# Weighing an expert result on ScalarE and splitting the output stores three to one

## The diff under test

For the early tiles ScalarE multiplies the second result by its probability in place in `yin`, one activation per tile: three tiles after the SiLU of tile 21, three after that of tile 22, then the other nine. VectorE keeps the product and sum of the first result tile by tile, and adds the weighed second results of a whole piece (two or three tiles) with one `tensor_tensor`. `fin_ready` counts pieces now, not tiles; spans 0 and 1 are both stored once three pieces are done. SyncE issues the stores of time steps 0 to 2, ScalarE those of time step 3.

```diff
+    FIRST_PIECES = [(2 * n, 2 * n + 2) for n in range(EARLY_SPANS[1][1] // 2)]
+    PIECES_DONE = {span: len(FIRST_PIECES) + max(n - 1, 0) for n, span in enumerate(EARLY_SPANS)}
...
             def store_early(span):
-                eng.wait_ge(S.fin_ready, span[1])
+                eng.wait_ge(S.fin_ready, PIECES_DONE[span])
                 store_steps(eng, *span, steps)
...
-            store_results(sp, range(0, STEPS // 2))
+            store_results(sp, range(0, STEPS - 1))
...
             act.wait_ge(S.hid_ready, NT)
+            def weigh_second(span):
+                act.wait_ge(yin_loaded[span], 16)
+                for k in range(*span):
+                    act.activation(yin[:, k, 1, :], yin[:, k, 1, :], ACT.Identity, scale=prob[:, k, 1:2]).then_inc(S.second_weighed, 1)
+
             for k in range(EARLY, TILES):
                 shared_silu(k)
-            store_results(act, range(STEPS // 2, STEPS))
+                if k >= TILES - 2:
+                    weigh_second(EARLY_SPANS[k - TILES + 2])
+            for span in EARLY_SPANS[2:]:
+                weigh_second(span)
+            store_results(act, range(STEPS - 1, STEPS))
...
                 for k in range(k0, k1):
                     dve.scalar_tensor_tensor(out=h2_all[:, k, :], in0=yin[:, k, 0, :], scalar=prob[:, k, 0:1], in1=h2_all[:, k, :],
                                              op0=ALU.mult, op1=ALU.add).then_inc(S.mid_ready, 1)
-                for k in range(k0, k1):
-                    dve.wait_ge(S.mid_ready, k + 1)
-                    dve.scalar_tensor_tensor(out=h2_all[:, k, :], in0=yin[:, k, 1, :], scalar=prob[:, k, 1:2], in1=h2_all[:, k, :],
-                                             op0=ALU.mult, op1=ALU.add).then_inc(S.fin_ready, 1)
+                dve.wait_ge(S.mid_ready, k1)
+                dve.wait_ge(S.second_weighed, k1)
+                dve.tensor_tensor(h2_all[:, k0:k1, :], yin[:, k0:k1, 1, :], h2_all[:, k0:k1, :], ALU.add).then_inc(S.fin_ready, 1)
...
-                    combine(lead, lead + 2)
+                    combine(*FIRST_PIECES[lead // 2])
```

More of the change, by code:

```diff
@@ L232, in audio_tower_kernel @@
                  "sup_done sact_ready shid_ready sout_done sadded up_done act_ready hid_ready w_placed out_done yo_ready "
-                 "xgT_done xgT_copied mid_ready fin_ready weigh_ready mixed late_fin").split()
+                 "xgT_done xgT_copied mid_ready second_weighed fin_ready weigh_ready mixed late_fin").split()
         S = type("S", (), {n: sem(n) for n in names})
```

## The program it belongs to

```python
h = tok_ref(x, W, b)                               # (32, 92, 128)
h = h + attn_ref(layernorm(h), init_states, A, B, C, D)
xt = layernorm(h).reshape(-1, 128)
shared = silu(xt @ sw1) * (xt @ sw3) @ sw2
scores = xt @ gate_w.T
_, idx = top_k(scores + biases, 2)
topv, _ = top_k(scores, 2)
p = sigmoid(topv); p = p / sum(p)
y = einsum('eth,ehd->etd', silu(xt @ w1[e]) * (xt @ w3[e]), w2)
out = h + comb(p, one_hot(idx)) @ y + shared
```

## Where the time went without the edit

| what | us |
|---|---|
| median of 3 runs | 232.63 (232.37 to 232.85) |
| profiled execution, its own time | 233.43 |
| its span in the trace | 231.7 |
| PE busy | 212.8 (92%) |
| DVE busy | 171.8 (74%) |
| ACT busy | 115.1 (50%) |
| POOL busy | 99.9 (43%) |

### Its profile

How to read it: one execution, slowest core, us unless ns; L and a number is a source line. 1 busy time by engine, 2 the same in 40 slices (tenths; PEclk the granted TensorE clock), 3 DMA queues, 4 the chain that set the end, 5 groups by cost and what they waited for, 6 DMA issues and landing times.

```text
span 231.7 us, 6167 instructions
## 1 busy us (share of the span) xinstructions
PE 212.8 (92%) x1841; PEld 207.5 (90%) x1841; DVE 171.8 (74%) x779; ACT 115.1 (50%) x418; POOL 99.9 (43%) x122
## 2 busy tenths in 40 slices
PE   1889999999999999896999799999999999999970
PEld 1789999999999999884999699999999999989860
DVE  0467798989898988787796577777777777752692
ACT  2334555546464646545723156777755555553200
POOL 5000025545554454557600056666666666663000
PEclk9999999999999999999799999999999999999999
DMA  4499893010101011111312333333323331101995
GB/s 127 89 212 219 257 326 94 28 47 23 50 25 43 31 41 35 44 36 53 100 56 47 80 87 102 85 98 83 104 81 95 86 97 48 48 26 45 321 288 135
DMA packets 37217, 22.54 MB, mean 97 GB/s; under 512 B 16485, under 2 KB 35567, under 8 KB 37184
## 3 DMA queue, kind: packets, MB, share of 16 engines
q1 hardware_dynamic: 31712, 14.82, 24.5%
q0 software_dynamic: 3168, 6.13, 7.9%
q10 hardware_dynamic: 2304, 1.19, 1.8%
HBM read 13.88 MB, written 8.70 MB: 97 GB/s over the span
## 4 chain that ended last, share of the span: by engine, by line
PE 48%; issue 18%; POOL 16%; DMA 6%; DVE 4%; SPq 4%; ACT 1%; DVEq 0%; POOLq 0%
POOL results L413 16%; PE tok_ps L513 9%; PE y_ps L463 5%; PE V_ps L486 5%; PE V_ps L488 4%; DMA xin<-results 4%; PE V_ps L453 3%; PE xtok_ps L477 2%; PE V_ps L494 2%; PE y_ps L464 2%; PE xsT_ps L471 2%; SPq L316 2%; PE V_ps L543 2%; PE xtok_ps L555 2%; PE tok_ps L543 2%
## 5 line engine op out<-in xcount | busy, mean ns | idle before, releaser
L408 POOL DMA_INDIRECT routed<-send,slot_all x46 | 44.7, 971 | 66.4 <-ACT send L697 31.3
L413 POOL DMA_INDIRECT results<-yo,xg x53 | 52.0, 982 | 43.5 <-issue 24.0
L954 DVE COPY w_now<-w_all 128x768 f32 x53 | 38.9, 735 | 0.3 <-issue 0.3
L599 PE MATMUL tok_ps<-xgT,w_now 128*128 128x128 f32 x216 | 28.7, 276 | 0.3 <-ACT xgT L646 0.3
L646 ACT ACTIVATE XT<-V_ps 128x128 f32<-128x128 f32 x46 | 12.7, 277 | 32.5 <-PE V_ps L453 23.7
L599 PE MATMUL y_ps<-xgT,w_now 128*128 128x128 f32 x208 | 27.5, 275 | 0.0
L513 PE MATMUL tok_ps<-wT,xT 128*128 128x128 f32 x184 | 26.5, 289 | 0.3 <-DVE h_all L790 0.3
L599 PEld LDWEIGHTS tok_ps<-xgT,w_now 128*128 128x128 f32 x216 | 26.3, 192 | 0.5 <-ACT xgT L646 0.5
L599 PEld LDWEIGHTS y_ps<-xgT,w_now 128*128 128x128 f32 x208 | 25.3, 192 | 0.0
L513 PEld LDWEIGHTS tok_ps<-wT,xT 128*128 128x128 f32 x184 | 23.2, 198 | 0.4 <-issue 0.4
L766 DVE TENSOR_TENSOR hid<-act_h,tok_ps 128x256 f32<-128x256 f32 x31 | 13.1, 421 | 11.9 <-ACT act_h L732 10.2
(11 more groups left out here) (170 smaller groups left out, 519.6 us busy)
## 6 DMA issues: line engine op xcount, KB each, us to landing
xg<-routed SPq DMA_DIRECT2D x53, 66.0 KB, 1.9
xin<-in_x_dram SPq DMA_DIRECT2D x16, 128.0 KB, 3.2
w_all<-in_L_ffn_w_dram SPq DMA_DIRECT2D x2, 1024.0 KB, 7.7
xin<-results SPq DMA_DIRECT2D x5, 384.0 KB, 6.9
w_all<-in_L_ffn_w_dram SPq DMA_DIRECT2D x2, 512.0 KB, 10.1
xin<-results SPq DMA_DIRECT2D x2, 512.0 KB, 8.6
results<-yo,xg POOLq DMA_INDIRECT x53, 2.3
routed<-send,slot_all POOLq DMA_INDIRECT x46, 2.3
```

What stands on the lines that cost most here:

```text
L408: pool.indirect_dma_start(out=routed, out_offset=bass.IndirectOffsetOnAxis(ap=slot_all[:, k, j:j + 1], axis=0), in_=send[:, k, j, :], in_o ...
L413: pool.indirect_dma_start(out=results, out_offset=bass.IndirectOffsetOnAxis(ap=xg[:, k % XR, D:D + 1].bitcast(I32), axis=0), in_=yo[:, k % ...
L599: ins = pe.matmul(up_ps[t.index % 2][:, q * P:(q + 1) * P], w_now[:, t.index % 3, q * P:(q + 1) * P], xgT[:, t.index % 4, :], start=True, ...
L954: dve.tensor_copy(w_now[:, k % 3, :], w_all[:, bass.ds(expert(k, words), 1), :].rearrange("p a h -> p (a h)")).then_inc(S.w_placed, 1)
```

## A guess before measuring

SyncE's chain of output stores was taken to end last: third piece done at 221.8 us, plus 0.1, 9.9 us for 21 issues and 2.2 us landing gives a 234.0 us span; expected time 235.0 us, range 233.5 to 237.0 us.

## Timing with the edit

Slower: a run takes 1.8% more time than it did.

| | before | changed |
|---|---|---|
| median of 10 runs, us | 232.65 (232.00 to 234.18) | 236.98 (235.90 to 238.07) |
| profiled execution, its own time | 233.43 | 235.21 |
| its span | 231.7 | 233.5 |
| DVE busy, ACT busy | 171.8, 115.1 | 170.4, 119.8 |

The ratio is 1.0182, with a 95% interval of 1.0150 to 1.0214: the change makes the kernel slower by 1.5 to 2.1%.

What follows compares the result with a forecast made beforehand.

Steps and rivals of the forecast that it cites:

- long issue: Output stores before the change: one issue of 2.03 us; whether it comes back was left open, adding 1.6 us if so.
- The terms of the sum: SyncE's store chain: 21 issues at 0.47 us, 9.9 us from 221.8 + 0.1 us, plus 2.2 us landing: span 234.0 us.
- The way to the other side: Output stores: long issue disappears, SyncE's issues take 0.32 us, stores end by 228.6 us, about 231.8 us timed; faster 0.05.

## Review

### Why the prediction was right, and where its size was off

- **The main cause.** The forecast was that the output stores set the end, and that SyncE, with 21 stores issued one after another from a later start, would end later. That is what happened. Counted from the first load of the experts' results, SyncE ends issuing after 15.9 us in the kernel before (14 stores, 8.7 us from their first) and after 19.6 us in the changed kernel (21 stores, 9.9 us from a first at 9.7 us), in profiles of each without a long issue. That is 3.6 us more (19.58 less 15.94); the last landing is 0.3 us shorter, and the tail, which is the span from that load to the end, goes from 18.0 to 21.3 us. VectorE is done 14.8 us after that load in the one and 15.0 in the other: the computation didn't move the end by itself.
- **That it is the number of issues.** With all 28 stores on SyncE the tail grew by another 3.4 us over the changed kernel's first profile, 0.48 us for each of seven more issues (by 2.9 us over the profile of the same job, which held an issue of 1.10 us), and the kernel took 240.94 us beside 236.52 us for the changed one. With two groups of stores merged, so the same bytes in three issues fewer on SyncE, the tail shrank from 21.5 to 20.0 us, and no issue of the larger stores took over 0.47 us.
- **That the start counts.** The forecast had the first add wait for ScalarE's weighing, so that the third piece of VectorE's combining, which releases the first stores, ends at 221.8 us; it ended at 221.6 us, and in both cases 9.6 us after the first load. With the first stores released 1.3 us earlier and nothing else changed, the tail shrank from 21.5 to 20.4 us.
- **Both parts cost.** With the even split put back and the rest of the change kept, the kernel took 235.42 us beside 233.04 us for the kernel before, and the tail was 20.0 us: 1.3 to 1.5 us under the changed kernel but 2.0 us over the kernel before without its long issue. ScalarE then reaches its 14 stores only when the load has landed that its last weighings wait for, 11 us after the first load, where it began at 7.2 us before. So the 3 to 1 split relieves a queue that the weighing delays, and overloads the other. With the 3 to 1 split alone on the kernel before, the kernel took 235.30 us beside the same 233.04 us, and the tail was 20.5 us against 19.5 us, each with one long issue.
- **The terms of the sum.** Predicted were 9.9 us for 21 issues, 2.2 us of landing and a span of 234.0 us; measured were 10.1 us, 1.8 us and 233.5 us in the first profile. The time was 236.98 us, 2 us over the 235.0 forecast and at the upper edge of the range of 233.5 to 237.0 us: a change of 4.3 us where 2.3 were forecast. Two terms were mis-sized. First, the base: the sum started from a profiled execution of the kernel before that took 233.43 us, 0.8 us above the median of 232.65 us, and held an issue of 2.03 us; another profile of it, 232.40 us, had none over 0.53 us, and a tail 1.5 us shorter. The long issue was booked as a cost that may come back after the change (1.6 us); in fact it had been in the base. In four profiles of the changed kernel the longest issues were 0.45, 0.66, 0.83 and 1.10 us. Second, the sum had no term for the part ahead of the tail. In the changed kernel's traced executions the first load came from 212.0 to 213.5 us, and about 1.3 us of the latest one goes with a longer stretch at the lower clock (a granted clock of 0.70 between 110 and 120 us, where the kernel before had 0.83, the two levels being 1.2 and 2.4 GHz).
- **What stays open.** The tails without long issues lie 3.3 us apart, the medians 4.3 us in one job and 3.3 us in another, so one microsecond of the first job is not accounted for. The long issue was in one of two profiles of the kernel before; how often it comes isn't known. The executions of the changed kernel that were traced have spans up to 235.1 us; the longest timed ones had 236.3 us, and whether those lose their last microsecond to the clock or to a long issue wasn't seen. A longer or second stretch at the lower clock, with a first load after 213 us, stood in one of four profiles of the changed kernel, in three of the five kernels in between and in neither of the two of the kernel before: too few to say that the change brings it more often.
- **The way to the other side**, with the long issue gone and SyncE's issues at 0.32 us each, did not come. No issue of 2 us was seen in the changed kernel, but SyncE's took 0.43 us at the median in all four profiles. An issue takes that little only where the queue had been waiting: in the kernel before, the first of each pair took 0.32 us and the second 0.43. In the changed kernel, where SyncE doesn't wait between stores, the shortest was the very first, at 0.35 us.

The Trainium skill, page "DMA: Bandwidth & Descriptors", section "Issuing engines are not separate DMA queues", says that all issuing engines feed the same 16 DMA engines, and that spreading the issues only saves the time that the sequencer takes to initiate them, which it calls "usually small relative to the DMA itself". That spreading saves issue time fits: with 28 stores on SyncE a landing took 1.6 to 2.2 us, as with 21 on SyncE and 7 on ScalarE, and what grew was the chain of issues, from 10.1 to 13.5 us. That this time is small does not hold for the tail as a whole: one issue (0.43 us) is small beside one landing (1.8 us), but the issues add up one after another and the landings overlap.

### What to carry to other kernels

Stores at the end of a kernel are work of the engine that issues them: count them, multiply by the spacing that the trace shows (0.47 us here), and add that to the moment of the first release on each queue; the latest sum is a lower bound on the last issue's end, whatever the arithmetic engines save. Arithmetic ahead of the stores on an engine that also issues them holds its queue until what the arithmetic waits for has come (here from 7.2 us after the first load to 10.6 us or later), and moving its stores elsewhere only pays if the other queue has gaps. Before taking a profiled execution as the base of a sum, compare its own time with the median, and look for a single long issue in it.

### What the hardware showed that was not expected

**A long issue of a store goes with a transfer of instructions.** In the kernel before, SyncE's and ScalarE's issues from 225.0 us took 2.03 and 1.97 us. The DMA engines were busy for 0.91 of the first half microsecond and for 0.11 from 226.5 us on. The DMA view from 225.0 to 225.2 us shows a transfer of instructions at that moment (packets, MB, share):

```profile
q1 hardware_dynamic: 51, 0.03, 56.8%
q8 instruction: 1, 0.02, 50.6%
```

A transfer of 0.02 MB on q8 stands also at 225.2 us beside the 1.80 us issue of the kernel with the 3 to 1 split alone (at 225.0 us), and at 222.9 us beside issues of 1.10 and 1.09 us, on both queues at once, in a profile of the changed kernel:

```profile
L294 SPq DMA_DIRECT2D out_dram<-h_all x2: 430/764/1098, 222.6 to 223.1; - x2
L294 ACTq DMA_DIRECT2D out_dram<-h_all x2: 367/729/1091, 222.7 to 223.1; - x2
```

The smaller transfer on q14 (0.01 MB) stands within 0.3 us of the longest issue in four further profiles: at 228.4 us (0.66 us, the changed kernel), 229.1 us (0.79 us, first span released earlier), 229.4 us (0.73 us, all stores on SyncE) and 229.8 us (0.83 us, the changed kernel). In the other four the same transfer came with little: the longest issues were 0.45 to 0.53 us. That the fetch causes the wait was not isolated; shown is the coincidence, in seven profiles, and that no issue of over 0.6 us stands without such a transfer.

**ScalarE's queue issues stores beside its activations.** In the changed kernel the first store starts at 224.01 us, 0.01 us after the first of the three activations that stand ahead of it in the program. What the store waits for is the load that these activations wait for, not their end. The Trainium skill, page "Perfetto Trace Analysis", section "Sequencer Loop", has the sequencer push engine instructions into a queue and go on reading. By that the store need not wait for the three to end, and the trace agrees. But it did wait until the first of them could start, 1.4 us after ScalarE had run dry, although its own tiles were ready at 221.6 us, when SyncE began to store: here an activation whose load was missing held the stores behind it.
